# Idle identity matmuls, a split on GpSimd, direct peaks and paired quantising in a four-layer decoder kernel

### Which function is being tuned?

```python
def _layernorm(x, eps=1e-05):
    m = jnp.mean(x, axis=-1, keepdims=True)
    v = jnp.var(x, axis=-1, keepdims=True)
    return (x - m) / jnp.sqrt(v + eps)
...
# cross-attention (layers 0 to 3) and the sparse self-attention of layer 3: 16 heads of 8
softmax(q @ k.T * scale [+ bias or mask]) @ v
...
# feed-forward of layers 1 and 3
def bitlinear(x, W, b):
    w_scale = jnp.clip(jnp.mean(jnp.abs(W)), EPS, None)
    Wq = _ste(W, jnp.clip(jnp.round(W / w_scale), -1.0, 1.0) * w_scale)
    x_scale = jnp.clip(jnp.max(jnp.abs(x), axis=-1, keepdims=True), EPS, None)
    xq = _ste(x, jnp.clip(jnp.round(x * (QB / x_scale)), -QB - 1.0, QB) * (x_scale / QB))
    return jnp.einsum('bnd,hd->bnh', xq, Wq) + b
```

### Which lines change?

TensorE multiplies the identity with itself, 512 columns at a time, without using the result: 14 times ahead of each layer norm's transposes (not the first), 18 times behind a cross-attention's query products, and 24 times ahead of a quantised feed-forward's transposes. In the softmax stages the query and key parts behind the first half's high one are made on VectorE, the DMAs are issued half by half, the split of the maxima moves from VectorE to GpSimd, scores run three batches ahead, and the first three batches subtract the maxima by a second matmul from the turned peaks, without the DMA. The quantised feed-forwards take their tokens' scales in pairs of batches instead of halves, leave out most of the clips, and interleave the pairs with the products; in the gated one half of the products with the squares moves from GpSimd to VectorE, and the squaring of four batches is placed on ScalarE.

```diff
@@ -318,8 +322,14 @@
             act.activation(rstd[:], moments[:, :, 1], ACT.Sqrt, bias=ln_eps[:]).then_inc(
                 act_done, A.step("root" + again))
 
-        def ln_tensor(pe):
-
+        def keep_busy(pe, n, count):
+
+            for _ in range(count):
+                pe.matmul(by_batch(n), ident16[:], over_batches(ident16[:], HB), start=True, stop=True)
+
+        def ln_tensor(pe, busy=14):
+
+            keep_busy(pe, 1, busy)
             for h in range(2):
                 pe.wait_ge(vec_done, V.after(f"xn{h}"))
...
+            direct = 3
...
             def peaks_bank(b):
-                return 7 - b % 2 if grouped else 7
+                return 6 + b % 2 if grouped and b != 2 else 7
...
+            def stack_copies(queue, t):
+
+                for h in range(2):
+                    for m in range(PARTS):
+                        stack_queries_of(queue, m, h, t)
+                        if not early:
+                            stack_keys_of(queue, m, h, t)
...
+                    stack_copies(sync, 0)
                     if not early:
                         ones_ahead(sync, "L3")
-                    for b in range(B):
+                    for b in range(direct, B):
                         sync.wait_ge(peaks_copied, done + b + 1)
                         for t in range(2):
                             first = TILE * t + stack_rows
                             sync.dma_start(query_stack[first:first + PARTS, :, b],
-                                           peaksT[PARTS * HH * t:PARTS * HH * (t + 1), b % 2]).then_inc(
+                                           peaksT[TILE * t:TILE * t + PARTS * HH, b % 2]).then_inc(
                                 peaks_placed[b % 2], 16)
-                        if not early and 2 <= b:
-                            stack_ahead(sync, "L3", ahead_copies[2 * b - 4:2 * b - 2])
+                        if not early:
+                            at = 12 * (b - direct) // (B - direct)
+                            stack_ahead(sync, "L3", ahead_copies[at:12 * (b + 1 - direct) // (B - direct)])
 
...
+                        pe.matmul(psum[0:128, peaks_bank(b), 2 * T:3 * T], peak_parts[:], ident16[:], start=True,
                                   stop=True).then_inc(peaks_turned, 1)
 
                     def turned(b, h):
 
-                        if h == 0:
-                            pe.wait_ge(peaks_placed[b % 2], 32 * ((done + b) // 2 + 1))
+                        if h == 0 and b < direct:
+                            pe.wait_ge(peaks_copied, done + b + 1)
+                        elif h == 0:
+                            pe.wait_ge(peaks_placed[b % 2], placed(b))
...
+                        rows = stack_rows if b < direct else stack_rows + PARTS
                         for i in range(HB):
                             for t in range(2):
                                 last = pe.matmul(by_batch(4 + t)[:, i],
-                                                 tile_of(key_stack, t, HB * h + i, b, stack_rows + PARTS),
-                                                 tile_of(query_stack, t, HB * h + i, b, stack_rows + PARTS),
-                                                 start=True, stop=True)
+                                                 tile_of(key_stack, t, HB * h + i, b, rows),
+                                                 tile_of(query_stack, t, HB * h + i, b, rows),
+                                                 start=True, stop=b >= direct)
+                                if b < direct:
+                                    tile, pair = slice(TILE * t, TILE * t + PARTS * HH), HB * h + i
+                                    last = pe.matmul(by_batch(4 + t)[:, i],
+                                                     peak_rows[tile, pair:pair + 1].broadcast_to([PARTS * HH, T]),
+                                                     peaksT[tile, b % 2], start=False, stop=True)
                         last.then_inc(turned_made, 1)
...
+                    else:
+                        keep_busy(pe, 1, 18)
 
                     for b in range(2):
                         scores(b, 0)
                         scores(b, 1)
                     turn_peaks(0)
-                    for b in range(B):
+                    turned(0, 0)
+                    scores(2, 0)
+                    turn_peaks(1)
+                    turned(0, 1)
+                    scores(2, 1)
+                    weigh(0, 0)
+                    scores(3, 0)
+                    scores(3, 1)
+                    for b in range(1, B):
                         turned(b, 0)
-                        if b + 1 < B:
-                            turn_peaks(b + 1)
+                        if b == 1:
+                            turn_peaks(2)
+                        if b + 3 < B:
+                            scores(b + 3, 0)
+                        weigh(b - 1, 1)
                         if b + 2 < B:
-                            scores(b + 2, 0)
-                        if b:
-                            weigh(b - 1, 1)
+                            turn_peaks(b + 2)
                         turned(b, 1)
-                        if b + 2 < B:
-                            scores(b + 2, 1)
-                        if b and not grouped:
+                        if b + 3 < B:
+                            scores(b + 3, 1)
+                        if not grouped:
                             turn_sums(b - 1)
                         weigh(b, 0)
                     weigh(B - 1, 1)
...
-                    def key_rest_step():
+                    def key_parts_steps():
                         vec.wait_ge(act_done, A.after("khigh"))
                         rest(vec, key_rest, by_batch(4, 2), k_b, key_parts[:, 0]).then_inc(vec_done, V.step("krest"))
+                        vec.wait_ge(vec_done, V.after("krest"))
+                        vec.tensor_copy(key_parts[:, 1], key_rest).then_inc(vec_done, V.step("kmid"))
+
+                    def query_parts_steps(h):
+                        high, mid, low = (half(query_parts[:, m], h) for m in range(PARTS))
+                        left = half(query_rest, h)
+                        if h:
+                            vec.wait_ge(pe_done, P.after("q1"))
+                            if q_b is None:
+                                ins = vec.tensor_copy(high, by_batch(6 + h))
+                            else:
+                                ins = vec.tensor_scalar(high, by_batch(6 + h), q_b, None, ALU.add)
+                            ins.then_inc(vec_done, V.step("qhigh1"))
+                            vec.wait_ge(vec_done, V.after("qhigh1"))
+                        else:
+                            vec.wait_ge(act_done, A.after("qhigh0"))
+                        rest(vec, left, by_batch(6 + h), q_b, high).then_inc(vec_done, V.step(f"qrest{h}"))
+                        vec.wait_ge(vec_done, V.after(f"qrest{h}"))
+                        vec.tensor_copy(mid, left).then_inc(vec_done, V.step(f"qmid{h}"))
+                        vec.wait_ge(vec_done, V.after(f"qmid{h}"))
+                        vec.tensor_tensor(low, left, mid, ALU.subtract).then_inc(vec_done, V.step(f"qlow{h}"))
...
+                    def split(b):
+
+                        high, mid, low = (peak_parts_of(j) for j in range(PARTS))
+                        whole, left = (x.rearrange("p (t q) -> p t q", t=2) for x in (stack_max[:, b % 2], row_rest[:]))
+                        at = 3 * (done + b)
+                        pool.wait_ge(half_max, 2 * (done + b) + 2)
+                        if done + b:
+                            pool.wait_ge(peaks_turned, done + b)
+                        pool.tensor_copy(high, whole).then_inc(part_made, 1)
+                        pool.wait_ge(part_made, at + 1)
+                        pool.tensor_tensor(left, whole, high, ALU.subtract).then_inc(part_made, 1)
+                        pool.wait_ge(part_made, at + 2)
+                        pool.tensor_copy(mid, left).then_inc(part_made, 1)
+                        pool.wait_ge(part_made, at + 3)
+                        pool.tensor_tensor(low, left, mid, ALU.subtract).then_inc(peaks_split, 1)
+
+                    for b in range(B):
+                        split(b)
...
                     for b in range(2):
                         largest(b, 0)
                         largest(b, 1)
-                        split(b)
                     for b in range(B):
-                        more = b + 2 < B
+                        more = b + 3 < B
                         if bias is not None:
                             bias_turned(b, 0)
+                        if b == 0:
+                            largest(2, 0)
                         if mask is not None and b:
                             keep_allowed(b - 1, 1)
-                        if more:
-                            largest(b + 2, 0)
+                        if b and more:
+                            largest(b + 3, 0)
```

(168 more changed lines are left out.)

222 lines of the change are left out of this document (89 added, 133 removed).

### What did one profiled run look like?

One profiled execution on the slowest core, in us unless ns is written; L12 is line 12 of the kernel. 1 busy time (PEld: TensorE's weight loads), 2 busy tenths in 40 slices (PEclk: granted clock), 3 DMA queues, 4 the chain that ended last, 5 costly groups with the idle time before them and its releaser, 6 DMA issues. The chain is left out here.

```text
span 883.8 us, 13170 instructions
## 1 busy us (share of the span) xinstructions
PE 554.1 (63%) x5110; PEld 306.4 (35%) x5110; DVE 559.3 (63%) x1179; ACT 336.7 (38%) x545; POOL 170.1 (19%) x125
## 2 busy tenths in 40 slices
PE   5999863763741367447545457499955877477633
PEld 2365542442321234223333234343343334133412
DVE  4798956875785468687000368557763685488467
ACT  3156643536473234154232234433312244223333
POOL 1894430000134100103000000006623000300030
PEclk9899995556775655556555557579977587678665
DMA  9300112000011110002000010000003110200000
GB/s 376 148 1 1 37 41 73 4 3 0 0 36 41 41 34 4 1 0 73 6 2 1 27 48 4 1 1 0 1 4 113 49 39 27 72 4 3 2 1 24
DMA packets 20157, 29.65 MB, mean 34 GB/s; under 512 B 3774, under 2 KB 15614, under 8 KB 19454
## 3 DMA queue, kind: packets, MB, share of 16 engines
q1 hardware_dynamic: 15342, 24.08, 8.0%
q10 hardware_dynamic: 4752, 4.72, 1.7%
HBM read 11.56 MB, written 0.52 MB: 14 GB/s over the span
## 5 line engine op out<-in xcount | busy, mean ns | idle before, releaser
L861 DVE TENSOR_REDUCE row_max<-psum 128x8 f32<-128x1024 f32 x80 | 96.7, 1220 | 61.0 <-PE psum L611 60.4
L747 ACT ACTIVATE probsT<-psum 128x1024 f32<-128x1024 f32 x64 | 65.5, 1023 | 83.2 <-PE psum L641 82.8
L337 POOL TENSOR_TENSOR residual<-residual,weights_L 128x1024 f32<-128x1024 f32 x7 | 15.0, 2149 | 265.0 <-DVE normed L308 251.7
L611 PE MATMUL psum<-scratch 48*128 48x128 bf16 x640 | 45.0, 288 | 31.1 <-DMA scratch<-scratch 26.9
L641 PE MATMUL psum<-scratch 51*128 51x128 bf16 x640 | 44.0, 281 | 31.1 <-DMA scratch<-peaksT 28.4
L2197 PE MATMUL psum<-normedT_padded,weights_L 128*128 128x512 f32 x128 | 62.3, 631 | 0.0
L2012 PE MATMUL psum<-scratch,weights_L 128*32 128x8 f32 x1016 | 37.5, 211 | 37.0 <-ACT scratch L2054 37.0
L1980 DVE TENSOR_TENSOR residual<-residual,psum 128x1024 f32<-128x1024 f32 x1 | 1.2, 1221 | 76.0 <-PE psum L2025 76.0
L326 PE MATMUL psum<-weights_C,normed 128*128 128x128 f32 x80 | 19.8, 411 | 46.4 <-DVE normed L308 46.4
L611 PEld LDWEIGHTS psum<-scratch 48*128 48x128 bf16 x640 | 28.0, 125 | 60.1 <-issue 52.2
L661 PE MATMUL psum<-probsT,mean_values 128*18 128x128 f32 x768 | 45.7, 381 | 0.3
(11 more groups left out here) (362 smaller groups left out, 1234.9 us busy)
## 6 DMA issues: line engine op xcount, KB each, us to landing
scratch<-scratch SPq DMA_DIRECT2D x34, 128.0 KB
scratch<-scratch SPq DMA_DIRECT2D x60, 64.0 KB
scratch<-scratch ACTq DMA_DIRECT2D x60, 64.0 KB
weights_L<-in_L SPq DMA_DIRECT2D x1, 3160.0 KB, 19.1
weights_L<-in_L SPq DMA_DIRECT2D x1, 2561.0 KB, 24.7
weights_L<-in_L SPq DMA_DIRECT2D x1, 1958.0 KB, 13.1
weights_L<-in_L SPq DMA_DIRECT2D x1, 1476.0 KB, 6.7
scratch<-ternary_L SPq DMA_DIRECT2D x10, 128.0 KB
```

The costliest lines, as they stand in the source:

```text
L611: last = pe.matmul(by_batch(2 * h + t)[:, i], tile_of(query_stack, t, HB * h + i, b), tile_of(key_stack, t, HB * h + i, b), start=alone, s ...
L747: act.activation(flat(probsT[:, heads]), banks(4, 2) if bias is None else flat(biased_scores[:, heads]), ACT.Exp, scale=scale if bias is N ...
L861: vec.tensor_reduce(out, psum[:, 2 * h:2 * h + 2, :].rearrange("p t (i k) -> p t i k", k=T), AXIS_X, ALU.max).then_inc(half_max, 1)
```

### How fast was the old version?

| what | value |
|---|---|
| median of 3 runs | 885.25 us (882.6 to 888.13) |
| profiled execution | 885.57 us, span 883.8 us |
| busy over the span: PE, VectorE, ScalarE, GpSimd | 63%, 63%, 38%, 19% |
| mean granted TensorE clock | 0.696 |
| granted clock, 330 to 345 us (second cross-attention) | 0.50 |
| granted clock, 510 to 555 us (third cross-attention) | 0.50, 0.61, 0.73 |
| granted clock, 690 to 750 us (self-attention of layer 3) | 0.61, 0.73, 0.74, 0.83 |
| granted clock, 600 to 645 us (experts) | 1.00 |
| TensorE matmuls, 318 to 358 us: weighing, turned scores, scores, peaks' turn | 16.1 + 9.5 + 7.5 + 1.9 = 35.0 us |
| VectorE, 318 to 358 us: maxima, the three steps of normalising and their reciprocal, split | 14.7 + 3.1 + 2.5 + 2.2 + 1.8 + 4.1 = 28.4 us |

### Did it help?

Change in run time: +1.7%.

The kernel after takes 901.23 us in the median of 4 runs (900.28 to 906.36), 886.69 us the kernel before on the same chips: a ratio of 1.0168, 95% interval 1.0093 to 1.0243. It is slower, by 0.9 to 2.4%. Its profiled execution has a span of 899.7 us (883.8 before); TensorE is busy for 672.3 us of it (554.1), VectorE for 538.0 (559.3), and the mean granted clock is 0.738 (0.696).

A forecast was written before the change was run, and what follows sets the result against it. In steady softmax batches TensorE was taken as the nearest bound (35.0 us of 38.7), VectorE next where the clock rises. Loops 12, starts 25, idle multiplications 10 and feed-forwards 14 sum to 61 us, so 824 us, range 790 to 862.

The forecast's parts named there:

- the price of these matmuls: Softmax stages, first three batches: direct peaks add 16 matmuls a batch, about 1.2 us, at 0.61 us for eight neighbours.
- The quantised feed-forwards: Each drops 8 clips of 0.43 us and a larger one, and overlaps pairs of batches: 7 us each, 14 in all.
- The idle multiplications: They fit into the layer norm's 5.83 us wait and shorten products behind it by about 1 us in ten places: 10 us.
- The strongest way to end slower: Clock doesn't rise, idle multiplications overrun waits, direct matmuls lengthen a TensorE-bound loop: about 895 us; slower by over 1% had 0.04.
- The starts of the five softmax stages: Transfers issued once the first half is ready, first three batches without the peaks' DMA: 5 us a stage, 25 in all.
- The loops behind the starts: Steady batches of the softmax stages: nearly nothing at the lower clock, 2 to 3 us a stage overall, 12 over five.

### Why was the prediction wrong, and where it was right?

**The main cause.** The change was forecast at 824 us, 61 us faster, and took 901 us, 1.7% slower. In the first three of the eight batches of each of five softmax stages TensorE subtracts the row maxima (the peaks) by a second matmul of 24 rows, in turn with the scores' matmul of 48 rows, and each change between 24 and 48 rows makes the next matmul start 217 ns behind the one before, where equal rows let them start every 53 ns on average (both at a granted clock of 0.50; at 1.00 the trace has 158 ns a change, between 711 and 713 us). Sixteen matmuls of a half batch took 3.47 us. With the 24 rows padded to 48 by zeros they took 0.83 us, and the kernel 817.2 us instead of 901.2, in one run. Thirty such halves at 2.64 us are 79 us, near the 84 us measured. With the matmuls in pairs of equal rows, which halves the changes, a half took 1.76 us and the kernel 849.2 us, in one run too.

**The step that failed** is the price of these matmuls. The prediction took 16 added matmuls a batch at 0.61 us for eight, 1.2 us a batch, by a neighbour in the trace of before: matmuls of 48 and of 51 rows, two at a time, one in the lower and one in the upper rows of the array. That was a fair price for equal rows: padded to 48, the added matmuls cost 0.83 us a half against some 0.40 without them, 0.9 us a batch. I didn't ask what a mixed shape does to neighbours that overlap. Measured, a direct batch has 6.9 us of such matmuls (two halves of 3.47 us) instead of 0.8, so those added cost 6.1 us a batch, five times the 1.2.

The trace of before has no 24-row matmul between 48-row ones, but it has another change of rows, which I overlooked. The matmul that turns the peaks (L623 of the kernel before) has 128 rows and stands between eight of 51 rows and eight of 48:

```profile
318.82 0.30 PE L623 MATMUL psum<-ident,peak_parts 128*48 128x128 bf16 x1
319.06 0.61 PE L611 MATMUL psum<-scratch 48*128 48x128 bf16 x8
...
320.01 0.61 PE L641 MATMUL psum<-scratch 51*128 51x128 bf16 x8 [0.35 <-ACT probsT L747]
320.41 0.64 PE L611 MATMUL psum<-scratch 48*128 48x128 bf16 x8
```

Behind that one matmul the next start comes after 0.24 us, with no wait for another engine recorded; where 48 rows follow 51, eight take 0.40 us to the next start, 50 ns apiece. So the trace priced a change from 128 to 48 rows near the 217 ns, and it shows that not every difference in rows costs: 51 to 48 doesn't.

The Trainium skill has the rule that was missing: "TensorEngine Tiling (Array Packing)", section Tiling Modes, Key Properties, says that changing the tiling mode, and not just the tile, drains TensorE; it gives no price. The traces agree: changes after every matmul took 3.47 us a half, changes after every second 1.76, none 0.83. They show the times alone; that a drain of TensorE is what passes in them rests on the page.

**Two other explanations fell.** That neighbours lie in the same rows of the array is not the cause: without direct peaks, with four and four in the same rows, eight took 0.62 us against 0.61 when the lower and upper rows took turns, and the kernel 824.4 us in one run against 829.2. Here "TensorE: Matmul & The Clock Gate" of the Trainium skill, Part 3 (Packing small matmuls), says that weights load beside running matmuls only when their row groups differ; the trace with 48 rows throughout does not agree, and the measurement decides: the peaks' weights begin to load at 304.00 us, in the rows in which the scores' matmuls have just started (303.99, lower and upper). Nor does adding onto a result that has just been written wait: with 48 rows throughout, the peaks' matmul still came right behind the scores' on the same result, and pairs started every 107 ns.

**The rest of the sum held.** With the 24 rows padded to 48, and all else of the change, the kernel took 817.2 us in one run, 67 us below before on the same chip, where the sum was 61 us. Without the direct peaks it took 829.2 us, 55 us below.

- The quantised feed-forwards were to gain 14 us and gained 6.55 + 7.47 = 14.0 us. The parts of that term, fewer clips and overlapped pairs, were not measured apart, so that both sizes were right is not shown.
- The idle multiplications were to gain 10 us and gained about 7 net (835.8 without against 829.2 with them, no direct peaks): the layer norms' transposes fell from 20.1 to 13.0 us and the query products from 14.9 to 9.9, but in the recurrence, where TensorE had little idle time to fill, they put the transposes 3.5 us later. The strongest way to end slower that the prediction gave named such overruns. It named the direct matmuls too, but only at a lower clock and at their small price, so it led to 895 us for a reason that wasn't the one; that the measured 901 us lies close to it is luck.
- The starts of the five softmax stages were to gain 25 us, and did: in the change the first turned scores came 24.4 us sooner after the stages' starts, all five together (6.4 in the second cross-attention), the idle multiplications' part in them included. Without direct peaks that was 7.5 us, so most of it came from leaving out the peaks' DMA.
- The loops behind the starts were to gain 12 us. In the change they lost 56.2, by the matmuls above; with 48 rows throughout they gained 26.8 (one run), without direct peaks 34.2. So the loop gained more than I gave it; which part of the change did that, no run takes apart.

### What carries over to other kernels?

Before a small matmul is priced by a neighbour's rows, compare the number of rows that each contracts over: neighbours of 24 and 48 rows cost 217 ns apiece where equal ones cost 53, and zeros that brought both to the same size took that cost away. Sizes needn't be equal (51 beside 48 cost nothing); where between 24 and 48 the limit lies no run here shows. Where padding isn't possible, put all matmuls of one size together, since half as many changes cost half as much (1.76 against 3.47 us). Idle multiplications pay where TensorE truly waits; where it has work of its own ahead of the wait, count that work first.

### What did the runs show of the hardware that was not expected?

TensorE's granted clock did not follow its busy time. Between 330 and 345 us the change had TensorE busy for 15.00 of 15 us, most of it with matmuls of 24 and 48 rows in turn, and the clock stood at 0.50, the lower level of 1.2 GHz; between 350.5 and 364 us, with none of 24 rows, it was busy for 8.97 of 13.5 us at 1.00, the full 2.4 GHz. The kernel before, which has no matmuls of 24 rows at all, also stood at 0.50 between 330 and 345 us, busy for 11.74 of 15 us. A busy share read off the page says little about the work that gets done, or about the clock. What in the two stretches set the clock is not told apart by any run here.
